# Queries stored without the diagonal of zeros, scores as one product per head over 64 rows, and a new order of the turns

## The chip, the cores and the metric

One core of a Trainium2 chip runs the whole program. The metric is the time on the device in microseconds, the median of several executions.

## What is computed

A layer of attention and a mixture-of-experts layer on `x` of 8 x 512 x 128 in float32. The attention has 16 heads of 64; queries are grouped in buckets of 8. Four heads attend to their own and the two neighbouring buckets (24 keys), twelve attend to their own bucket and to a bucket mixed by a learned sort matrix `R` (16 keys).

```python
# four local heads
dots = einsum('bnie,bnje->bnij', blq, look_around(blk))      # 8 queries x 24 keys of a bucket
local_out = einsum('bnij,bnje->bnie', softmax(dots), look_around(blv))
# twelve sorted heads
R = softmax(relu(einsum('bud,bdv->buv', feats, W)))          # 64 x 64 buckets
bk2 = concatenate([einsum('buv,bvtd->butd', R, bk), bk])     # mixed and own keys; the same for values
dots2 = einsum('buie,buje->buij', bq, bk2) * dh ** -0.5
sink_out = einsum('buij,buje->buie', softmax(dots2), bv2)
x = x + out @ w_out + b_out                                  # then layer norm, gate, experts, residual MLP
```

## The kernel before

The attention runs in four turns of two sequences each (a loop of three turns in `TURN_ORDER`, then a last one in `LAST_ORDER`), each turn in four chunks of four heads, each chunk in four units (a pair of heads, one sequence). A unit has five steps: S (scores on TensorE, then masking and maxima on VectorE), E (exponential on ScalarE), P (softmax on VectorE), T (transposes on TensorE, copied out by ScalarE), V (product with the values on TensorE, copied out by ScalarE). The other words of an order are projections and turned copies (`q.1.0`: queries of chunk 1, part 0), which go through three banks of PSUM in turn. Every engine takes its share of the steps in the order in which the words stand, so the order sets what each engine waits for. Queries of a pair of heads lie in `q_diag` with 32 columns of one head above 32 columns of the other, zeros in the other two quarters, so that one product over 128 rows yields the scores of both. The feed-forward part follows the four turns.

Of the kernel before, what the change touches and what calls it, by code (L numbers as in the profile page):

```python
# [12 lines left out]
P = 128  # L13
# [7 lines left out]
W = 8  # L21
SEQ = BUCKETS * W
TURNS = 4
TOK = 2 * SEQ
# [5 lines left out]
HALF = 32  # L30
# [62 lines left out]
def layer_norm_rows(nc, small, out, x, n, wide=PART):  # L93

    for t in range(n):
# [10 lines left out]

UNIT_STEPS = {"S": "scores", "E": "exp", "P": "softmax", "T": "to keys", "V": "values"}
TURN_ORDER = """
    S0 v.1.0 E0 v.1.1 P0 k.1.0
    S1 v.1.2 rt.1 k.1.1 T0 k.1.2 k.1.3 E1 next_norm.stats P1 v.1.3  # L110
    S2 vr.1.0 vr.1.1 V0 vr.1.2 vr.1.3 ffn_norm.x1 kn.1.0 T1 E2 kn.1.1 kn.1.2 P2
    S3 q.1.0 V1 kn.1.3 q.1.1 q.1.2 q.1.3 T2 E3 kr.1.0 kr.1.1 v.2.0 v.2.1 P3 v.2.2 kr.1.2 kr.1.3 rt.2 V2 ffn_norm.scale_y
        T3
    S4 k.2.0 k.2.1 k.2.2 V3 E4 P4 out.0.0
    S5 v.2.3 k.2.3 E5 out.0.1 P5 T4 kn.2.0 kn.2.1
    S6 kn.2.2 V4 kn.2.3 vr.2.0 vr.2.1 ffn_norm.y E6 P6 T5
    S7 vr.2.2 vr.2.3 q.2.0 V5 q.2.1 kr.2.0 kr.2.1 E7 T6 v.3.0 q.2.2 next_norm.0 kr.2.2 kr.2.3 v.3.1 q.2.3 P7 V6 v.3.2
        ffn_base rt.3 T7 ffn_norm.rows
    S8 k.3.0 at.0 E8 next_norm.1 P8 k.3.1 k.3.2 V7 k.3.3 at.1
    S9 v.3.3 out.1.0 E9 T8 kn.3.0 kn.3.1 gates P9 kn.3.2 kn.3.3 gating.shift  # L120
    S10 vr.3.0 vr.3.1 E10 P10 T9 out.1.1 V8 gating.exp vr.3.2 vr.3.3
    S11 q.3.0 kr.3.0 kr.3.1 q.3.1 E11 kr.3.2 kr.3.3 P11 T10 gating.choose q.3.2 q.3.3 xt.0 V9 xt.1
    S12 k.0.0 V10 next_x E12 v.0.0 prefix T11 next_bias v.0.1 gating.locate P12
    S13 feats.0 k.0.1 V11 out.2.0 E13 T12 P13
    S14 feats.1 out.2.1 E14 P14
    S15 v.0.2 V12 T13 q.0.0 feats.2 v.0.3 V13 gating.slots E15 q.0.1 T14 k.0.2 q.0.2 dispatch.0.4 logits.0 logits.1 P15
        T15 R.shift V14 dispatch.4.8 R.exp R.scale k.0.3 q.0.3 V15 out.3.0 out.3.1
"""
LAST_ORDER = """
    v.1.0 v.1.1 v.1.2 v.1.3 ffn_norm.x1  # L130
    S0 E0 k.1.0 P0 k.1.1
    S1 rt.1 k.1.2 T0 E1 P1 vr.1.0 vr.1.1
    S2 V0 k.1.3 vr.1.2 vr.1.3 T1 kn.1.0 E2 kn.1.1 P2 kn.1.2
    S3 kn.1.3 v.2.0 q.1.0 q.1.1 V1 E3 kr.1.0 kr.1.1 q.1.2 q.1.3 P3 T2 kr.1.2 kr.1.3 ffn_norm.scale_y v.2.1 V2 T3
    S4 k.2.0 v.2.2 E4 P4 rt.2
    S5 V3 k.2.1 k.2.2 out.0.0 E5 P5 T4 v.2.3 k.2.3
    S6 vr.2.0 vr.2.1 out.0.1 E6 ffn_norm.y T5 kn.2.0 V4 P6 vr.2.2 vr.2.3 ffn_base
    S7 kn.2.1 kn.2.2 kn.2.3 q.2.0 V5 q.2.1 kr.2.0 kr.2.1 v.3.0 q.2.2 E7 ffn_norm.rows kr.2.2 kr.2.3 T6 q.2.3 P7 v.3.1 V6
        rt.3
    S8 T7 k.3.0 E8 P8  # L140
    S9 at.0 k.3.1 k.3.2 k.3.3 at.1 v.3.2 E9 P9 V7 v.3.3 T8
    S10 kn.3.0 kn.3.1 out.1.0 gates gating.shift T9 gating.exp vr.3.0 vr.3.1 out.1.1 E10 V8 kn.3.2 kn.3.3 P10
    S11 vr.3.2 vr.3.3 V9 gating.choose T10 q.3.0 E11 kr.3.0 kr.3.1 q.3.1 q.3.2 kr.3.2 kr.3.3 P11 q.3.3 prefix
    S12 V10 E12 T11 gating.locate gating.slots P12 V11
    S13 E13 out.2.0 P13
    S14 T12 out.2.1 V12 T13 ri.0 E14 V13 ri.1 P14 dispatch.0.4
    S15 dispatch.4.8 T14 ri.2 E15 V14 P15 ri.3 ri.4 T15 out.3.0 V15 ri.5 ri.6 out.3.1 ri.7
"""


# [169 lines left out]
def attention_block(nc, ctx, x_sb, ident, vecs, w_gate, base_dram, A):  # L320


    def sb(name, cols, dt=F32):
        return ctx.enter_context(nc.sbuf_tensor(name, [P, cols], dt))
# [19 lines left out]
    KEYS = 2 * TOK + 64  # L344
    keys = sb("keys", 2 * KEYS + 2 * TOK)
    keys_loc = sb("keys_loc", 4 * PAD)
    q_diag = sb("q_diag", 4 * TOK)


    vals = [sb(f"vals{i}", 16 * 256) for i in range(2)]  # L350
# [350 lines left out]
    def _(act):  # L701
# [6 lines left out]
        def turn(it, steps, banks):  # L708
# [5 lines left out]
            for step in steps:  # L714
# [49 lines left out]
                elif kind == "rt":  # L764
                    empty(step, r_t[:, :], bank(banks, step))
                elif kind == "q":
                    c, n = step[1:]
                    full(act, banks, step)
                    if steps is FIRST and n == 0:
                        act.wait_ge(zeroed, 2)  # L770
                    src = bank(banks, step)
                    for j in range(2):
                        ins = nc.scalar.copy(view(q_diag, 64 * j, 64, n * 1024 + j * HALF, [[64, 2 * GROUPS], [1, HALF]]),  # L773
                                             src[64 * j:64 * j + 64, :].rearrange("p (g q) -> p g q", q=HALF))
                    ins.then_inc(work_act, 1)
                elif kind == "kn":
                    c, n = step[1:]
                    empty(step, k_nat[:, n * 512:n * 512 + 512], bank(banks, step))
                elif kind == "vr":
                    c, n = step[1:]  # L780
                    if c > 1 and n == 0:
                        act.wait_ge(sorted_stored, it * 192 + 64 * (c - 1))
                    empty(step, view(v_re, 0, P, n % 2 * 1024 + n // 2 * 64, [[P, W], [1, 64]]),
                          bank(banks, step).rearrange("p (t d) -> p t d", t=W))
                elif kind == "exp":
                    u = step[1]
                    n = GROUPS * (24 if u < 4 else 16)

                    act.wait_ge(shifted_ready, it * UNITS + (u + 1))
                    nc.scalar.activation(shifted[:, 0:n], shifted[:, 0:n], ACT.Exp,  # L790
                                         scale=1.0 if u < 4 else DH ** -0.5).then_inc(exped, 1)
                elif kind == "to keys":
                    u = step[1]
                    act.wait_ge(e_full, it * UNITS + (u + 1))
                    if u < 4:
                        ins = nc.scalar.copy(p_t[u % 2][0:WIDE, :], ps_e[0:WIDE, :])
                    else:
                        ins = nc.scalar.copy(p_t[u % 2][:, 0:512].rearrange("p (r q) -> p r q", r=2),  # L798
                                             ps_e[:, :].rearrange("p (r q) -> p r q", r=2)[:, :, 0:256])
                    ins.then_inc(e_done, 1)  # L800
                elif kind == "values":
                    u = step[1]
                    c, pp, b = u // 4, u // 2 % 2, u % 2
                    if u % 4 == 0 and c:
                        full(act, banks, ("out", c - 1, 1))
                    act.wait_ge(o_full, it * UNITS + (u + 1))
                    if c == 0:
                        ins = nc.scalar.copy(att_t[:, pp * TOK + b * SEQ:pp * TOK + (b + 1) * SEQ], ps_o)
                    else:
                        ins = nc.scalar.copy(view(att_t, 0, P, pp * TOK + b * SEQ, [[64, GROUPS], [HALF, 2], [1, HALF]]),  # L810
                                             view(ps_so, 0, P, 512, [[HALF, GROUPS], [512, 2], [1, HALF]]))
                    ins.then_inc(o_done, 1)

        act.wait_ge(zero_ready, 1)
        nc.scalar.copy(vals[0][:, :], zero[:, :].to_broadcast([P, 16 * 256])).then_inc(zeroed, 1)
        nc.scalar.copy(q_diag[:, :], zero[:, :].to_broadcast([P, 4 * TOK])).then_inc(zeroed, 1)
        for n in range(2):
            transposed(n)
        turn(-1, FIRST, first_banks())
# [231 lines left out]
    def _(pe):  # L1051
# [8 lines left out]
        def turn(it, steps, banks):  # L1060
# [28 lines left out]
            def scores(u):  # L1089
# [5 lines left out]
                    all_emptied([("q", c, 3), ("kr", c, 3), ("k", c, 3)])  # L1095
                if u:
                    pe.wait_ge(s_done, it * UNITS + u)
                if c == 0:
                    for g in range(GROUPS):
                        for half in range(2):  # L1100
                            n = HALF_WIDE
                            moving = view(keys_loc, 0, P, (pp * 2 + b) * PAD + g * 64 + half * 3 * W, [[1, n]])
                            o = (pp * 16 + b * 8 + g) * P + half * 64
                            last = nc.tensor.matmul(ps_s[64 * half:64 * half + 64, g * P:g * P + n], q_diag[:, o:o + 64], moving,
                                                    start=True, stop=True)
                else:
                    for pos in range(GROUPS):
                        for r in range(2):
                            g, half = pos // 2 * 2 + r, pos % 2
                            moving = view(keys, 0, P, (0 if own_first(c) else KEYS) + pp * TOK + b * 64 + g * 8 + half * 4,  # L1110
                                          [[P, W], [KEYS, 2], [1, 4]])
                            o = (pp * 16 + b * 8 + g) * P + half * 64
                            last = nc.tensor.matmul(ps_s[64 * r:64 * r + 64, pos * 64:pos * 64 + 64], q_diag[:, o:o + 64], moving,  # L1113
                                                    start=True, stop=True)
                last.then_inc(s_full, 1)

            def to_keys(u):
# [693 lines left out]
```

## Time and profile before

| what | value |
| --- | --- |
| time, median of 3 (lowest, highest) | 710.55 us (709.3, 710.64) |
| the profiled execution: its time, its span | 712.58 us, 710.8 us |
| busy: TensorE, its weight loads, VectorE, ScalarE, GpSimd | 666.1, 492.7, 448.1, 391.0, 114.2 us |
| granted TensorE clock over the span | 0.993 |
| 24 to 166 us, about one turn: TensorE, VectorE, ScalarE busy | 136.61, 98.26, 84.68 us |
| 166 to 307 us | 136.65, 99.15, 80.92 us |
| 307 to 449 us | 137.68, 99.07, 82.94 us |
| 449 to 592 us | 134.92, 93.77, 78.32 us |
| TensorE's first wait, for VectorE's normalised rows | 11.2 us |

The table is read from the profile's first part, from the times and from the view by stretches. A product in float32 that the program writes stands in the trace as two matmul records. Records overlap, since matmuls are pipelined: a group's busy time divided by its count is what one record costs, while the mean beside it is how long one record lasts.

### The profile page before, as it was taken

How to read it: one execution, taken by the hardware profiler on the slowest of the kernel's cores; microseconds unless marked ns; L12 is line 12 of the kernel's file. 1: busy time of each engine (PE TensorE's matmuls, PEld its weight loads, DVE VectorE, ACT ScalarE, POOL GpSimd, SP SyncE). 2: the span in 40 equal slices, each digit the busy share in tenths (PEclk: the TensorE clock that was granted, in tenths of full speed). 3: DMA queues.
4: the chain of work that ended last, by engine and by line, in shares of the span. 5: the costliest groups of instructions: out<-in, count | busy, mean ns of one | idle time of the engine just before them, and what ended most of it. 6: DMA issues, size and time to landing. Idle time of an engine off the chain costs nothing. (4 is left out here: it accounts for less than half of the span.)

```text
span 710.8 us, 24761 instructions
## 1 busy us (share of the span) xinstructions
PE 666.1 (94%) x10294; PEld 492.7 (69%) x10294; DVE 448.1 (63%) x1187; ACT 391.0 (55%) x691; POOL 114.2 (16%) x159
## 2 busy tenths in 40 slices
PE   3899999999999998989999999999999799999995
PEld 2567768677677776776777777767776667766774
DVE  4197776764977766649687666677765646632244
ACT  6657475644675646537656565375665247444431
POOL 8400011004001100130011002200100400405560
PEclk9999999999999999999999999999999899999999
DMA  9385252504153443032534531441524402133317
GB/s 264 70 257 144 64 141 57 155 3 107 37 145 63 120 102 109 15 93 43 138 67 116 124 87 35 115 110 58 121 73 110 151 2 94 52 117 112 110 53 243
DMA packets 86424, 72.48 MB, mean 102 GB/s; under 512 B 7558, under 2 KB 79916, under 8 KB 86188
## 3 DMA queue, kind: packets, MB, share of 16 engines
q1 hardware_dynamic: 84012, 66.10, 35.1%
q0 software_dynamic: 2304, 4.81, 2.1%
q8 instruction: 84, 1.38, 0.8%
q14 instruction: 24, 0.20, 0.1%
HBM read 27.88 MB, written 25.31 MB: 75 GB/s over the span
## 5 line engine op out<-in xcount | busy, mean ns | idle before, releaser
L712 ACT COPY hidden<-work 128x512 f32<-128x512 f32 x120 | 68.7, 587 | 74.0 <-PE work L1231 57.1
L773 ACT COPY q_diag<-work 64x512 f32<-64x512 f32 x128 | 74.3, 580 | 24.9 <-PE work L1239 23.6
L1239 PE MATMUL work<-xn_cur,w_qkv 128*128 128x512 f32 x160 | 82.7, 622 | 4.0 <-ACT xn_turned L738 3.0
L1231 PE MATMUL work<-w_qkv,xn_turned 128*128 128x256 f32 x256 | 69.2, 404 | 2.5 <-ACT xn_turned L706 1.3
L1159 PEld LDWEIGHTS ps_so<-p_t,vals 64*64 64x64 f32 x3072 | 50.4, 135 | 25.7 <-issue 24.5
L1290 PE MATMUL work<-w_out,att_t 128*128 128x128 f32 x512 | 65.2, 282 | 0.0
L1486 ACT ACTIVATE hidden<-ps_h,cols 128x512 f32<-128x512 f32 x56 | 38.0, 689 | 49.4 <-PE ps_h L1683 47.9
L1290 PEld LDWEIGHTS work<-w_out,att_t 128*128 128x128 f32 x512 | 61.3, 195 | 5.6 <-issue 4.5
L1159 PE MATMUL ps_so<-p_t,vals 64*64 64x32 f32 x3072 | 55.7, 221 | 4.1 <-issue 2.4
L1113 PEld LDWEIGHTS ps_so<-keys,q_diag 128*64 128x64 f32 x1536 | 49.4, 139 | 12.5 <-issue 9.0
L1113 PE MATMUL ps_so<-keys,q_diag 128*64 128x64 f32 x1536 | 56.1, 227 | 1.0 <-ACT q_diag L773 1.0
L1231 PEld LDWEIGHTS work<-w_qkv,xn_turned 128*128 128x128 f32 x256 | 46.0, 194 | 13.3 <-issue 5.3
L906 DVE TENSOR_TENSOR s_masked<-ps_so,mask_quad 128x512 f32<-128x512 f32 x48 | 33.1, 690 | 31.1 <-PE ps_so L1113 30.3
L1239 PE MATMUL work<-xn_turned,w_qkv 128*128 128x512 f32 x96 | 48.1, 610 | 0.1
L712 ACT COPY known_cols<-work 128x512 f32<-128x512 f32 x60 | 32.8, 588 | 27.7 <-PE work L1265 18.1
L908 DVE TENSOR_REDUCE shifted<-s_masked 128x128 f32<-128x512 f32 (+1 forms) x64 | 45.8, 715 | 2.2
L810 ACT COPY att_t<-ps_so 128x512 f32<-128x512 f32 x48 | 28.2, 588 | 34.1 <-PE ps_so L1159 31.1
L1024 DVE COPY keys<-work 128x512 f32<-128x512 f32 x48 | 30.9, 687 | 24.0 <-PE work L1277 23.7
L798 ACT COPY p_t<-ps_e 128x512 f32<-128x512 f32 x48 | 28.2, 587 | 28.7 <-PE ps_e L1130 24.8
L1035 DVE TENSOR_TENSOR x_sb<-x_sb,work 128x512 f32 (+1 forms) x32 | 22.0, 686 | 33.3 <-PE work L1290 33.2
L1239 PEld LDWEIGHTS work<-xn_cur,w_qkv 128*128 128x128 f32 x160 | 26.2, 189 | 22.3 <-issue 12.0
L502 DVE TENSOR_TENSOR p_wide<-probs,mask_quad 128x512 f32<-128x512 f32 x48 | 33.2, 692 | 9.2 <-PE ps_e L1130 7.6
(269 smaller groups left out, 1156.2 us busy)
## 6 DMA issues: line engine op xcount, KB each, us to landing
vals<-hidden SPq DMA_DIRECT2D x192, 64.0 KB
sorted_values<-known_cols SPq DMA_DIRECT2D x48, 256.0 KB, 4.1
vals<-sorted_values SPq DMA_DIRECT2D x24, 512.0 KB, 4.8
vals<-hidden SPq DMA_DIRECT2D x48, 80.0 KB
disp<-keys SPq DMA_DIRECT2D x1, 2112.0 KB, 8.8
xe_all<-disp SPq DMA_DIRECT2D x8, 264.0 KB, 4.1
x_sb<-in_x_dram SPq DMA_DIRECT2D x4, 512.0 KB, 7.3
moe<-keys SPq DMA_DIRECT2D x1, 2048.0 KB, 15.0
```

The costliest lines, as they stand in the source:

```text
L502: return nc.vector.tensor_tensor(p_wide[:, 0:GROUPS * n].rearrange("p (a m b) -> p a m b", m=shape[1], b=shape[2]), view(probs, 0, P, 0, s ...
L712: nc.scalar.copy(dst, src).then_inc(work_act, 1)
L773: ins = nc.scalar.copy(view(q_diag, 64 * j, 64, n * 1024 + j * HALF, [[64, 2 * GROUPS], [1, HALF]]), src[64 * j:64 * j + 64, :].rearrange( ...
L906: nc.vector.tensor_tensor(masked, scores, mask, ALU.mult).then_inc(s_done, 1)
L908: nc.vector.tensor_reduce(dst, src, AX_X, ALU.add).then_inc(picked, 1)
L1024: nc.vector.tensor_copy(mixed_keys(pp, b, [[P, W], [1, 64]]), bank(banks, step).rearrange("p (t q) -> p t q", t=W)).then_inc(work_dve, 1)
L1113: last = nc.tensor.matmul(ps_s[64 * r:64 * r + 64, pos * 64:pos * 64 + 64], q_diag[:, o:o + 64], moving, start=True, stop=True)
L1159: last = nc.tensor.matmul(ps_so[64 * j:64 * j + 64, 512 * (half + 1) + g * HALF:512 * (half + 1) + g * HALF + HALF], vals[c % 2][rows, o:o ...
L1231: last = nc.tensor.matmul(w[:, h * 256:h * 256 + 256], xn_turned[:, (2 * n + h) * P:(2 * n + h) * P + P], view(w_qkv, 0, P, 2048 + c * 256 ...
L1239: nc.tensor.matmul(free_bank(step, *xt(c, n)), w_qkv[:, o:o + P], tokens[:, part * 512:part * 512 + 512], start=True, stop=True).then_inc( ...
L1290: last = nc.tensor.matmul(w[:, t * P:t * P + P], att_t[:, o:o + P], w_out[:, (2 * c + pp) * D:(2 * c + pp) * D + D], start=(pp == 0), stop ...
L1486: nc.scalar.activation(h_t[i][:, c * 512:c * 512 + 512], ps_h[:, c * 512:c * 512 + 512], GELU, bias=bias(c)).then_inc(h_done, 1)
```

## The change

`q_diag` becomes `q_cols` of half the width, without zeros; ScalarE copies a bank of queries in one instruction of 128 partitions instead of two of 64, and the zeroing of `q_diag` at the start goes. Each score product over 128 rows and 64 columns of weights becomes two, one a head, over 64 rows and 32 columns, that write 32 partitions each; TensorE raises the semaphore `pe_passed` once ahead of each unit's scores. The words of both orders are laid out anew (of the last turn's order the first lines are shown).

```diff
-    S0 v.1.0 E0 v.1.1 P0 k.1.0
-    S1 v.1.2 rt.1 k.1.1 T0 k.1.2 k.1.3 E1 next_norm.stats P1 v.1.3
-    S2 vr.1.0 vr.1.1 V0 vr.1.2 vr.1.3 ffn_norm.x1 kn.1.0 T1 E2 kn.1.1 kn.1.2 P2
-    S3 q.1.0 V1 kn.1.3 q.1.1 q.1.2 q.1.3 T2 E3 kr.1.0 kr.1.1 v.2.0 v.2.1 P3 v.2.2 kr.1.2 kr.1.3 rt.2 V2 ffn_norm.scale_y
-        T3
-    S4 k.2.0 k.2.1 k.2.2 V3 E4 P4 out.0.0
-    S5 v.2.3 k.2.3 E5 out.0.1 P5 T4 kn.2.0 kn.2.1
-    S6 kn.2.2 V4 kn.2.3 vr.2.0 vr.2.1 ffn_norm.y E6 P6 T5
-    S7 vr.2.2 vr.2.3 q.2.0 V5 q.2.1 kr.2.0 kr.2.1 E7 T6 v.3.0 q.2.2 next_norm.0 kr.2.2 kr.2.3 v.3.1 q.2.3 P7 V6 v.3.2
-        ffn_base rt.3 T7 ffn_norm.rows
-    S8 k.3.0 at.0 E8 next_norm.1 P8 k.3.1 k.3.2 V7 k.3.3 at.1
-    S9 v.3.3 out.1.0 E9 T8 kn.3.0 kn.3.1 gates P9 kn.3.2 kn.3.3 gating.shift
-    S10 vr.3.0 vr.3.1 E10 P10 T9 out.1.1 V8 gating.exp vr.3.2 vr.3.3
-    S11 q.3.0 kr.3.0 kr.3.1 q.3.1 E11 kr.3.2 kr.3.3 P11 T10 gating.choose q.3.2 q.3.3 xt.0 V9 xt.1
-    S12 k.0.0 V10 next_x E12 v.0.0 prefix T11 next_bias v.0.1 gating.locate P12
-    S13 feats.0 k.0.1 V11 out.2.0 E13 T12 P13
-    S14 feats.1 out.2.1 E14 P14
-    S15 v.0.2 V12 T13 q.0.0 feats.2 v.0.3 V13 gating.slots E15 q.0.1 T14 k.0.2 q.0.2 dispatch.0.4 logits.0 logits.1 P15
-        T15 R.shift V14 dispatch.4.8 R.exp R.scale k.0.3 q.0.3 V15 out.3.0 out.3.1
+    S0 rt.1 E0 k.1.0 v.1.0 P0 k.1.1
+    S1 v.1.1 v.1.2 next_norm.stats v.1.3 T0 k.1.2 E1 vr.1.0 vr.1.1 P1 k.1.3
+    S2 ffn_norm.x1 kn.1.0 vr.1.2 vr.1.3 kn.1.1 T1 E2 P2
+    S3 kn.1.2 q.1.0 q.1.1 V0 q.1.2 kn.1.3 V1 q.1.3 T2 kr.1.0 kr.1.1 E3 v.2.0 V2 P3 v.2.1 kr.1.2 kr.1.3 rt.2 T3
+        ffn_norm.scale_y v.2.2
+    S4 k.2.0 V3 E4 v.2.3 k.2.1 ffn_norm.y k.2.2 P4 k.2.3
+    S5 ffn_base out.0.0 out.0.1 T4 E5 ffn_norm.rows vr.2.0 vr.2.1 P5 V4 kn.2.0 kn.2.1
+    S6 next_norm.0 vr.2.2 vr.2.3 T5 E6 P6 kn.2.2 kn.2.3
+    S7 V5 v.3.0 v.3.1 q.2.0 kr.2.0 kr.2.1 v.3.2 T6 q.2.1 E7 kr.2.2 kr.2.3 q.2.2 q.2.3 V6 P7
+    S8 k.3.0 at.0 E8 P8 T7 k.3.1
+    S9 at.1 k.3.2 rt.3 V7 k.3.3 T8 gates E9 v.3.3 gating.shift out.1.0 vr.3.0 vr.3.1 P9
+    S10 gating.exp kn.3.0 kn.3.1 out.1.1 E10 P10 V8 T9 kn.3.2 vr.3.2 vr.3.3 gating.choose V9 kn.3.3
+    S11 q.3.0 kr.3.0 kr.3.1 q.3.1 q.3.2 E11 next_norm.1 kr.3.2 kr.3.3 P11 T10 q.3.3 xt.0 xt.1
+    S12 prefix k.0.0 V10 gating.locate E12 k.0.1 T11 P12 k.0.2
+    S13 v.0.0 next_x v.0.1 V11 E13 T12 P13
+    S14 out.2.0 E14 out.2.1 P14 feats.0
+    S15 next_bias feats.1 gating.slots T13 V12 feats.2 v.0.2 q.0.0 q.0.1 E15 T14 dispatch.0.4 V13 v.0.3 q.0.2 logits.0
+        logits.1 P15 R.shift V14 T15 q.0.3 R.exp R.scale k.0.3 V15 out.3.0 out.3.1 dispatch.4.8
 """
 LAST_ORDER = """
-    v.1.0 v.1.1 v.1.2 v.1.3 ffn_norm.x1
-    S0 E0 k.1.0 P0 k.1.1
-    S1 rt.1 k.1.2 T0 E1 P1 vr.1.0 vr.1.1
-    S2 V0 k.1.3 vr.1.2 vr.1.3 T1 kn.1.0 E2 kn.1.1 P2 kn.1.2
-    S3 kn.1.3 v.2.0 q.1.0 q.1.1 V1 E3 kr.1.0 kr.1.1 q.1.2 q.1.3 P3 T2 kr.1.2 kr.1.3 ffn_norm.scale_y v.2.1 V2 T3
-    S4 k.2.0 v.2.2 E4 P4 rt.2
...
+    v.1.0 rt.1 v.1.1 ffn_norm.x1 v.1.2
+    S0 v.1.3 k.1.0 E0 P0
+    S1 k.1.1 vr.1.0 vr.1.1 k.1.2 k.1.3 E1 P1 T0 kn.1.0 vr.1.2 vr.1.3
+    S2 kn.1.1 T1 E2 v.2.0 kn.1.2 P2
+    S3 q.1.0 V0 q.1.1 kn.1.3 q.1.2 V1 kr.1.0 kr.1.1 E3 q.1.3 P3 T2 kr.1.2 kr.1.3 ffn_norm.scale_y v.2.1 V2 v.2.2
+    S4 T3 k.2.0 ffn_norm.y k.2.1 rt.2 E4 P4 k.2.2 V3 v.2.3 k.2.3
...
 """
 
 
@@ -344,7 +343,7 @@
     KEYS = 2 * TOK + 64
     keys = sb("keys", 2 * KEYS + 2 * TOK)
     keys_loc = sb("keys_loc", 4 * PAD)
-    q_diag = sb("q_diag", 4 * TOK)
+    q_cols = sb("q_cols", 2 * TOK)
 
 
     vals = [sb(f"vals{i}", 16 * 256) for i in range(2)]
@@ -765,14 +764,7 @@
                     empty(step, r_t[:, :], bank(banks, step))
                 elif kind == "q":
                     c, n = step[1:]
-                    full(act, banks, step)
-                    if steps is FIRST and n == 0:
-                        act.wait_ge(zeroed, 2)
-                    src = bank(banks, step)
-                    for j in range(2):
-                        ins = nc.scalar.copy(view(q_diag, 64 * j, 64, n * 1024 + j * HALF, [[64, 2 * GROUPS], [1, HALF]]),
-                                             src[64 * j:64 * j + 64, :].rearrange("p (g q) -> p g q", q=HALF))
-                    ins.then_inc(work_act, 1)
+                    empty(step, q_cols[:, n * 512:n * 512 + 512], bank(banks, step))
                 elif kind == "kn":
                     c, n = step[1:]
                     empty(step, k_nat[:, n * 512:n * 512 + 512], bank(banks, step))
@@ -813,7 +805,6 @@
 
         act.wait_ge(zero_ready, 1)
         nc.scalar.copy(vals[0][:, :], zero[:, :].to_broadcast([P, 16 * 256])).then_inc(zeroed, 1)
-        nc.scalar.copy(q_diag[:, :], zero[:, :].to_broadcast([P, 4 * TOK])).then_inc(zeroed, 1)
         for n in range(2):
             transposed(n)
         turn(-1, FIRST, first_banks())
@@ -1095,23 +1086,28 @@
                     all_emptied([("q", c, 3), ("kr", c, 3), ("k", c, 3)])
                 if u:
                     pe.wait_ge(s_done, it * UNITS + u)
+                pe.sem_inc(pe_passed, 1)
                 if c == 0:
                     for g in range(GROUPS):
                         for half in range(2):
                             n = HALF_WIDE
                             moving = view(keys_loc, 0, P, (pp * 2 + b) * PAD + g * 64 + half * 3 * W, [[1, n]])
-                            o = (pp * 16 + b * 8 + g) * P + half * 64
-                            last = nc.tensor.matmul(ps_s[64 * half:64 * half + 64, g * P:g * P + n], q_diag[:, o:o + 64], moving,
-                                                    start=True, stop=True)
+                            o = (pp * 16 + b * 8 + g) * 64 + half * HALF
+                            for j in range(2):
+                                rows, at = slice(64 * j, 64 * j + 64), 64 * half + HALF * j
+                                last = nc.tensor.matmul(ps_s[at:at + HALF, g * P:g * P + n], q_cols[rows, o:o + HALF], moving[rows, :],
+                                                        start=True, stop=True)
                 else:
                     for pos in range(GROUPS):
                         for r in range(2):
                             g, half = pos // 2 * 2 + r, pos % 2
-                            moving = view(keys, 0, P, (0 if own_first(c) else KEYS) + pp * TOK + b * 64 + g * 8 + half * 4,
-                                          [[P, W], [KEYS, 2], [1, 4]])
-                            o = (pp * 16 + b * 8 + g) * P + half * 64
-                            last = nc.tensor.matmul(ps_s[64 * r:64 * r + 64, pos * 64:pos * 64 + 64], q_diag[:, o:o + 64], moving,
-                                                    start=True, stop=True)
+                            o = (pp * 16 + b * 8 + g) * 64 + half * HALF
+                            for j in range(2):
+                                moving = view(keys, 64 * j, 64, (0 if own_first(c) else KEYS) + pp * TOK + b * 64 + g * 8 + half * 4,
+                                              [[P, W], [KEYS, 2], [1, 4]])
+                                at = 64 * r + HALF * j
+                                last = nc.tensor.matmul(ps_s[at:at + HALF, pos * 64:pos * 64 + 64], q_cols[64 * j:64 * j + 64, o:o + HALF], moving,
+                                                        start=True, stop=True)
                 last.then_inc(s_full, 1)
 
             def to_keys(u):
```

## Rows read from the trace of the kernel before

**Rows 1.** The page's costliest groups: line, operation, names, shapes, count; busy, mean; idle before.

```profile
L712 ACT COPY hidden<-work 128x512 f32<-128x512 f32 x120 | 68.7, 587 | 74.0 <-PE work L1231 57.1
L773 ACT COPY q_diag<-work 64x512 f32<-64x512 f32 x128 | 74.3, 580 | 24.9 <-PE work L1239 23.6
...
L1159 PE MATMUL ps_so<-p_t,vals 64*64 64x32 f32 x3072 | 55.7, 221 | 4.1 <-issue 2.4
...
L1113 PE MATMUL ps_so<-keys,q_diag 128*64 128x64 f32 x1536 | 56.1, 227 | 1.0 <-ACT q_diag L773 1.0
```

**Rows 2.** Groups by line with shapes apart, TensorE's matmuls, same columns.

```profile
L1277 PE MATMUL work<-r_t,hidden 64*64 64x64 f32 x1536 | 28.1, 221 | 1.2 <-DVE keys L1024 0.6 <-ACT q_diag L773 0.5
...
L1104 PE MATMUL ps_so<-keys_loc,q_diag 128*64 128x72 f32 x512 | 19.7, 229 | 7.0 <-issue 4.2 <-ACT q_diag L773 1.9 <-DVE s_masked L906 0.9
```

**Rows 3.** Busy time by stretch: stretch, length; each engine (instructions); clock, DMA share, GB/s.

```profile
24.00:166.00 142.00, 136.61 (x2303) 98.92 (x2303) 98.26 (x258) 84.68 (x157) 11.44 (x10) 1.00 0.44 116
...
449.00:592.00 143.00, 134.92 (x2348) 99.12 (x2347) 93.77 (x257) 78.32 (x146) 13.03 (x24) 0.98 0.34 91
```

More of the change, by code:

```diff
@@ L128 @@
 """
 LAST_ORDER = """
-    v.1.0 v.1.1 v.1.2 v.1.3 ffn_norm.x1
-    S0 E0 k.1.0 P0 k.1.1
-    S1 rt.1 k.1.2 T0 E1 P1 vr.1.0 vr.1.1
-    S2 V0 k.1.3 vr.1.2 vr.1.3 T1 kn.1.0 E2 kn.1.1 P2 kn.1.2
-    S3 kn.1.3 v.2.0 q.1.0 q.1.1 V1 E3 kr.1.0 kr.1.1 q.1.2 q.1.3 P3 T2 kr.1.2 kr.1.3 ffn_norm.scale_y v.2.1 V2 T3
-    S4 k.2.0 v.2.2 E4 P4 rt.2
[L136 to L147, printed above, removed]
+    v.1.0 rt.1 v.1.1 ffn_norm.x1 v.1.2
@@ new lines @@
+    S0 v.1.3 k.1.0 E0 P0
[3 more added lines that the diff above has]
+    S4 T3 k.2.0 ffn_norm.y k.2.1 rt.2 E4 P4 k.2.2 V3 v.2.3 k.2.3
+    S5 ffn_base out.0.0 E5 P5 vr.2.0 vr.2.1
+    S6 T4 vr.2.2 vr.2.3 out.0.1 E6 V4 kn.2.0 P6 kn.2.1 T5 kn.2.2
+    S7 q.2.0 kn.2.3 v.3.0 V5 E7 v.3.1 ffn_norm.rows T6 kr.2.0 kr.2.1 q.2.1 q.2.2 kr.2.2 kr.2.3 q.2.3 v.3.2 rt.3 P7
@@ new lines @@
+    S8 at.0 E8 T7 V6 P8 k.3.0 k.3.1
+    S9 k.3.2 V7 E9 out.1.0 k.3.3 v.3.3 at.1 P9
+    S10 kn.3.0 T8 vr.3.0 vr.3.1 E10 gates gating.shift out.1.1 P10
+    S11 T9 gating.exp gating.choose kn.3.1 V8 vr.3.2 vr.3.3 q.3.0 kn.3.2 V9 kn.3.3 T10 q.3.1 E11 kr.3.0 kr.3.1 P11 q.3.2
+        q.3.3 kr.3.2 kr.3.3
+    S12 E12 V10 prefix T11 gating.locate P12
+    S13 E13 V11 gating.slots P13 T12
+    S14 E14 out.2.0 out.2.1 T13 dispatch.0.4 P14 V12 ri.0
+    S15 ri.1 V13 T14 ri.2 E15 ri.3 V14 P15 ri.4 T15 dispatch.4.8 out.3.0 V15 ri.5 ri.6 out.3.1 ri.7
```

## The prediction

> TensorE bounds the four turns: it is busy in 136.61 of 142 us in one and 134.92 of 143 us in another, while ScalarE works 84.68 and 78.32 us there [rows 3]. So removed TensorE time counts fully, and removed ScalarE time counts only where TensorE waits for it.
>
> ScalarE. 128 half copies of 580 ns, 74.3 us, become 64 copies of 128 partitions; at the 587 ns of such a copy that is 37.6 us, so about 36.7 us of ScalarE work goes [rows 1]. The 3.6 us zeroing of the diagonal at the start goes too, but TensorE's first wait there is for VectorE, so I count nothing.
>
> TensorE. The scores in the mixed chunks are 1536 records costing 56.1 us, 36.5 ns each [rows 1]. They become 3072 records over 64 rows and 32 columns. Products of 64 rows whose tiles alternate by row half already cost 55.7/3072 = 18.1 ns [rows 1] and 28.1/1536 = 18.3 ns [rows 2]. At that rate the new scores cost 56 us: no change. The local scores, 19.7 us for 512 records [rows 2], become 1024, 19 to 21 us. So TensorE's own work moves by about one us.
>
> What is left is TensorE's idle time, 5.4 and 8.1 us in the two turns shown, about 22 us over all four [rows 3], and short stalls that pipelined records hide. With 9 us less ScalarE work a turn, banks come free earlier, and the local scores' 7.0 us of idle time, part of it behind the query copies, can shrink [rows 2]. The new order must not open other waits. I take 2 us a turn, 8 us in all.
>
> The strongest way to the other side: tiles 32 columns wide overlap less than those 64 wide, so that a record costs 24 ns and not 18; 4096 records then add some 24 us, less the 8 gained, and the time is about 727 us.
>
> I predict 702.5 us, with a range of 690 to 721 us. Faster by over 0.2%: 0.62; within 0.2%: 0.10; slower: 0.28.

## The result, and the profile after

The change makes the kernel slower.

| what | before | after |
| --- | --- | --- |
| time, median (lowest, highest), 4 runs each | 710.6 us (709.3, 712.21) | 725.87 us (721.06, 730.02) |
| ratio, 95% interval | | 1.0206 (1.0157 to 1.0254) |
| profiled execution: time, span | 712.58, 710.8 us | 721.06, 719.3 us |
| spans and mean granted clock of the four runs after | | 719.3 at 0.991, 723.9 at 0.986, 724.4 at 0.979, 728.3 at 0.978 |

The profiled execution after is the fastest of its four, so the profile shows 8.5 us of the 15.3 us. First the engines' busy time and the queue that brings instructions, on the page of after (queue: packets, MB, share); before, that queue had 84 packets, 1.38 MB.

```profile
PE 667.6 (93%) x12342; PEld 490.5 (68%) x12342; DVE 442.4 (61%) x1187; ACT 346.3 (48%) x626; POOL 112.4 (16%) x159
...
q8 instruction: 101, 1.65, 0.9%
```

The page's costliest groups of after, which answer to [rows 1]:

```profile
L711 ACT COPY hidden<-work 128x512 f32<-128x512 f32 x120 | 69.4, 588 | 60.4 <-PE work L1227 38.6
...
L1109 PE MATMUL ps_so<-keys,q_cols 64*32 64x64 f32 x3072 | 56.1, 222 | 6.9 <-issue 6.6
...
L1155 PE MATMUL ps_so<-p_t,vals 64*64 64x32 f32 x3072 | 56.2, 222 | 4.4 <-issue 3.5
...
L711 ACT COPY q_cols<-work 128x512 f32<-128x512 f32 x64 | 37.5, 586 | 41.0 <-PE work L1235 41.0
```

And TensorE's groups of after with shapes apart, which answer to [rows 2]:

```profile
L1273 PE MATMUL work<-r_t,hidden 64*64 64x64 f32 x1536 | 28.8, 221 | 1.8 <-issue 1.8
...
L1098 PE MATMUL ps_so<-keys_loc,q_cols 64*32 64x72 f32 x1024 | 19.4, 224 | 4.4 <-issue 3.6 <-ACT q_cols L711 0.8
```

The work came out as costed: the query copies fell from 74.3 to 37.5 us, 3072 score records cost the same 56.1 us as 1536 did (18.3 ns each), the local ones 19.4 us. TensorE's busy time moved by 1.5 us. Its idle time (span less busy time) did not go down: it rose from 44.7 to 51.7 us.

Busy time by stretch shows where the span grew. For each kernel the first row is the three turns of the loop (from the first scores to the last turn's first projection of values), the second the last turn; columns as in [rows 3]. Before:

```profile
35.16:453.68 418.52, 406.07 (x7192) 300.82 (x7192) 297.87 (x773) 242.97 (x451) 39.35 (x36) 1.00 0.38 98
453.68:587.24 133.56, 126.75 (x2301) 93.42 (x2302) 85.82 (x223) 72.37 (x134) 11.00 (x12) 0.97 0.34 88
```

After:

```profile
35.22:459.66 424.44, 405.82 (x8728) 299.09 (x8728) 292.15 (x773) 211.92 (x403) 38.67 (x36) 1.00 0.37 96
459.66:595.94 136.28, 127.37 (x2814) 92.15 (x2814) 85.63 (x223) 64.41 (x122) 10.50 (x12) 0.97 0.34 90
```

The loop is 5.9 us longer, the last turn 2.7 us, and what grew is TensorE's idle time: 12.45 to 18.62 us and 6.81 to 8.91 us. TensorE's waits in the kernel after (line, what ended the wait, total, times, longest):

```profile
PE ps_so L1109 <- issue: 6.6, 6, 2.7
PE ps_so L1098 <- issue: 3.6, 2, 2.1
PE ps_so L1155 <- issue: 3.5, 3, 1.4
PE work L1244 <- DVE r_blk L872: 2.7, 1, 2.7
PE work L1261 <- DVE x_sb L1026: 2.5, 3, 0.8
PE work L1227 <- ACT hidden L711: 2.4, 1, 2.4
PE work L1273 <- issue: 1.8, 3, 0.8
```

And of TensorE's waits in the kernel before, those of the same two kinds:

```profile
PE ps_so L1104 <- issue: 4.2, 2, 2.5
...
PE ps_so L1159 <- issue: 2.4, 2, 2.1
...
PE ps_e L1130 <- issue: 1.1, 1, 1.1
...
PE work L1248 <- ACT hidden L712: 0.6, 1, 0.6
```

Two kinds stand there. Three are waits for another engine that the new order opened: `rt.1` right behind S0 waits for the sort matrix (2.7 us, against 0.6 us before for another bank), `vr.2` behind `out.0.1` for a bank that VectorE empties late (2.5 us), the last turn's start for ScalarE's copy (2.4 us). The "issue" rows are stops for which the profile shows nothing that TensorE waits for: 15.5 us in all after, 7.7 us before. The two of L1098, 3.6 us, at the starts of turns, stood there before too (4.2 us); the others rose from 3.5 to 11.9 us. The timeline of TensorE after, at two of them (start, length, line, shapes, count, idle before):

```profile
90.79 0.67 PE L1109 MATMUL ps_so<-keys,q_cols 64*32 64x64 f32 x34
91.39 1.01 PE L1155 MATMUL ps_so<-p_t,vals 64*64 64x32 f32 x54
93.83 0.41 PE L1155 MATMUL ps_so<-p_t,vals 64*64 64x32 f32 x10 [1.43 <-issue]
94.17 2.00 PE L1227 MATMUL work<-w_qkv,xn_turned 128*128 128x256 f32 x8
```

```profile
103.57 1.14 PE L1155 MATMUL ps_so<-p_t,vals 64*64 64x32 f32 x64
104.67 0.44 PE L1109 MATMUL ps_so<-keys,q_cols 64*32 64x64 f32 x17
105.48 0.87 PE L1109 MATMUL ps_so<-keys,q_cols 64*32 64x64 f32 x47 [0.37 <-issue]
```

The unit of 64 records stops after its 54th, or its 17th, with no wait between two records. They are the words `S7 V5` and `V6 P7 S8` of the new order: on TensorE two groups of small tiles now stand side by side. The trace's packet records say what came ahead of the stops' ends. Take every interval over 0.2 us between the starts of two neighbouring records of one group of small tiles (at most 72 columns), where a record costs 0.02 to 0.04 us otherwise and no wait lies between: the kernel after has 14 (13.7 us), the kernel before 2 (2.6 us), and 13 of the 14 end 1.2 to 1.6 us after an instruction packet (16 KB on queue q8) has ended. This is read here as TensorE having run out of instructions. Six of the 14, 5.6 us, lie at the two places shown, in each of the three turns of the loop.

### The profile page after: what moved, and what is told of

It reads as the page before. It is cut to its first block and busy times, and to the rows that moved or that the text cites. A ratio compares the mean times of both kernels' runs of the same rounds, so it can differ in the third digit from the quotient of the medians.

```text
span 719.3 us, 28863 instructions
## 1 busy us (share of the span) xinstructions
PE 667.6 (93%) x12342; PEld 490.5 (68%) x12342; DVE 442.4 (61%) x1187; ACT 346.3 (48%) x626; POOL 112.4 (16%) x159
## 3 DMA queue, kind: packets, MB, share of 16 engines
q8 instruction: 101, 1.65, 0.9%
## 5 line engine op out<-in xcount | busy, mean ns | idle before, releaser
L1109 PEld LDWEIGHTS ps_so<-keys,q_cols 64*32 64x32 f32 x3072 | 47.3, 109 | 25.6 <-issue 25.0
L1109 PE MATMUL ps_so<-keys,q_cols 64*32 64x64 f32 x3072 | 56.1, 222 | 6.9 <-issue 6.6
L1286 PE MATMUL work<-w_out,att_t 128*128 128x128 f32 x512 | 62.4, 278 | 0.0
L1286 PEld LDWEIGHTS work<-w_out,att_t 128*128 128x128 f32 x512 | 59.3, 192 | 2.5 <-issue 1.5
L711 ACT COPY q_cols<-work 128x512 f32<-128x512 f32 x64 | 37.5, 586 | 41.0 <-PE work L1235 41.0
L1235 PE MATMUL work<-xn_turned,w_qkv 128*128 128x512 f32 x96 | 49.6, 613 | 0.0
L802 ACT COPY att_t<-ps_so 128x512 f32<-128x512 f32 x48 | 28.2, 587 | 40.6 <-PE ps_so L1155 35.3
L782 ACT ACTIVATE shifted<-shifted 128x128 f32<-128x128 f32 (+1 forms) x64 | 20.9, 326 | 39.1 <-DVE shifted L906 39.1
L790 ACT COPY p_t<-ps_e 128x512 f32<-128x512 f32 x48 | 28.2, 588 | 20.7 <-PE ps_e L1126 20.6
L1473 POOL DMA_INDIRECT moe<-eo,xe_all x32 | 31.2, 975 | 44.2 <-DVE eo L1605 36.6
```

Of the source, the lines that this page charges most:

```text
L711: nc.scalar.copy(dst, src).then_inc(work_act, 1)
L1109: last = nc.tensor.matmul(ps_s[at:at + HALF, pos * 64:pos * 64 + 64], q_cols[64 * j:64 * j + 64, o:o + HALF], moving, start=True, stop=True)
L1235: nc.tensor.matmul(free_bank(step, *xt(c, n)), w_qkv[:, o:o + P], tokens[:, part * 512:part * 512 + 512], start=True, stop=True).then_inc( ...
L1286: last = nc.tensor.matmul(w[:, t * P:t * P + P], att_t[:, o:o + P], w_out[:, (2 * c + pp) * D:(2 * c + pp) * D + D], start=(pp == 0), stop ...
L1473: nc.gpsimd.indirect_dma_start(out=moe[:, :], out_offset=bass.IndirectOffsetOnAxis(ap=view(xe_all, 0, P, (4 * e + j) * ROW + D, [[1, 1]]). ...
```

## The experiments

The first theory, A, was that the doubled records starve TensorE of instructions whatever the order; its rival, B, that the new order is what costs. "Stops" below are the intervals in the middle of groups counted above. The first four runs cross the order with the products. Medians of before beside them: 710.73 us (first four) and 711.15 us (last two).

**All of the change but the orders.**

```diff
-TURN_ORDER, LAST_ORDER of the change
+TURN_ORDER, LAST_ORDER of before
```

> The change with the two orders of before put back: queries without zeros, one copy a bank, scores as 64-row products (4096 records instead of 2048), old order of the turns. Theory A, TensorE runs out of instructions: its instruction packets (16 KB on queue q8) rise from 84 to 101, and in runs of short tiled records it stands still in the middle of a group with nothing to wait for (13.5 us of such intervals in the changed kernel, 2.7 us before). It does not need the new order, so this kernel is slower than before, 715 to 730 us, with 6 us or more of such intervals. Theory B, the new order opens waits (for r_blk, x_sb, hidden): with the old order they go and ScalarE's gain is left, 702 to 709 us.

Measured: 708.23 us median of ten, ratio 0.9971 (0.9932 to 1.001). The packets (101) and the stops (8.1 us, read from the longest of the ten executions) rose as A says, and the time came out as B says. A falls as the main cause: with the same instructions in the old order the time is that of the kernel before, as far as can be measured.

**The orders alone.**

```diff
-TURN_ORDER, LAST_ORDER of before
+TURN_ORDER, LAST_ORDER of the change
```

> The kernel before with nothing but the two new orders: q_diag, two half copies a bank, 2048 score records. Theory A: the supply of instructions is as before (84 packets), so under 4 us of waits in the middle of groups and a time of 707 to 715 us. Theory B: the new order is what costs, 718 to 728 us.

Measured: 727.52 us, ratio 1.0268 (1.0196 to 1.0339), with 84 packets and 3.3 us of stops, about as few as before (2.6 us). The order alone, with before's copies and products, does as much harm as the whole change. Not all of it is what the change suffers: with the long half copies this order also waits for them, as the waits of this kernel show.

```profile
PE ps_so L1112 <- ACT q_diag L772: 3.5, 6, 0.7
PE work L1247 <- DVE r_blk L880: 2.9, 1, 2.9
PE work L1276 <- ACT q_diag L772: 2.7, 5, 0.6
PE work L1230 <- ACT hidden L711: 2.5, 1, 2.5
PE work L1264 <- DVE x_sb L1034: 2.2, 3, 0.8
PE ps_so L1103 <- ACT q_diag L772: 1.9, 1, 1.9
```

**The new order, half the records.** One product over all 128 rows in place of a pair; the scores of the two heads are then summed.

```diff
-                            for j in range(2):
-                                ... q_cols[rows, o:o + HALF], moving[rows, :]
+                            ... q_cols[:, o:o + 64], moving
```

> The changed kernel with each pair of score products written as one product over 128 rows and 64 columns of the same query buffer, so the two heads of a pair are summed together and the scores are other values; copies, order, semaphores and the columns streamed stay, only the number of records falls back from 4096 to 2048. Theory A: the waits in the middle of groups fall to under 4 us, packets to 84, and the time to 700 to 710 us, 15 us or more below the changed kernel. Theory B: the order is unchanged, so it stays at 718 us or more.

Measured: 718.89 us, ratio 1.012 (1.0067 to 1.0173). That is what B expected, but 7.0 us below the changed kernel, and the stops fall from 13.7 to 6.4 us. In the new order the records do cost.

**The old order, half the records.**

> As the kernel just before, but with the two orders of before: against the kernel before, only ScalarE's 128 half copies become 64 copies (and the zeroing goes); scores are summed over the two heads of a pair, other values. It prices the 36.7 us of ScalarE work alone. Both theories: 702 to 710 us; under theory A the difference to the split products in the same old order, 10 us or more, is the price of the records; under theory B that difference is under 2 us.

Measured: 706.34 us, ratio 0.9939 (0.9913 to 0.9964); 1.7 us of stops. So ScalarE's shorter copies (with the zeroing gone) are worth 4.4 us, and splitting the products costs 1.9 us in the old order, which is not clear of the noise, against 7.0 us in the new one. The stops rise by about as much in both, by 6.4 and 7.3 us. Its score records cost what they did before:

```profile
L1106 PE MATMUL ps_so<-keys,q_cols 128*64 128x64 f32 x1536 | 56.1, 227 | 0.5 <-ACT q_cols L712 0.5
```

**The changed kernel, four words moved.**

```diff
-    S0 rt.1 E0 k.1.0 v.1.0 P0 k.1.1
-    S1 v.1.1 v.1.2 next_norm.stats
+    S0 E0 k.1.0 v.1.0 P0 k.1.1
+    S1 v.1.1 rt.1 v.1.2 next_norm.stats
...
-    ... P4 k.2.3
-    S5 ffn_base out.0.0 out.0.1 T4
+    ... P4 out.0.0 k.2.3
+    out.0.1 S5 ffn_base T4
...
-    ... feats.2 v.0.2 q.0.0 q.0.1 E15 T14 dispatch.0.4 V13 v.0.3 q.0.2
+    ... feats.2 v.0.2 v.0.3 q.0.0 q.0.1 E15 T14 dispatch.0.4 V13 q.0.2
```

> The changed kernel with four words of the loop's order moved: rt.1 behind the first values of chunk 1 (its wait for r_blk, 2.7 us), out.0.0 and out.0.1 ahead of S5 (vr.2 waits 0.8 us a turn for a bank that VectorE empties only after the masking of S5, 2.5 us in all), v.0.3 next to v.0.2 (so that the local values land earlier; TensorE's 2.4 us wait at the start of the last turn, behind ScalarE that waits for them). The number of instructions is as in the changed kernel. Theory B1, these waits of TensorE for other engines are what the new order costs: they go, and with them 5 us or more, 714 to 721 us. Theory B2, the new order costs by runs of tiled records that empty TensorE's instructions, and by the clock that falls behind such stops: the named waits go, the stops in the middle of groups stay at 10 us or more, and the time stays at 721 to 727 us.

Measured: 718.72 us median of seven, ratio 1.0096 (1.0064 to 1.0128): 7.2 us below the changed kernel, as B1 expects. The waits for `r_blk` (the sort matrix), and for `x_sb` ahead of `vr.2`, are gone, the last turn's wait is 0.2 us; a wait of 1.6 us for `keys` is new. The stops stayed, 14.1 us. The waits of this kernel:

```profile
PE ps_so L1109 <- issue: 5.9, 4, 2.4
PE ps_so L1098 <- issue: 4.1, 2, 2.1
PE ps_so L1155 <- issue: 4.0, 3, 1.4
PE work L1227 <- ACT keys L711: 2.3, 2, 1.6
...
PE work L1227 <- ACT hidden L711: 0.2, 1, 0.2
```

**The changed kernel, the last turn's order put back.**

```diff
-LAST_ORDER of the change
+LAST_ORDER of before
```

> The changed kernel with the order of the last turn put back, the loop's order new. By the profiles of the full-row products in both orders the three turns of the loop lost 5.2 us to the new order and the last turn 4.9 us. If the cost lies in both, this kernel comes out between the two, 713 to 721 us, and its last turn some 5 us shorter than the changed kernel's; if it lies in the loop alone, 722 us or more; if in the last turn alone, 711 us or less.

Measured: 724.84 us, ratio 1.017 (1.0116 to 1.0224), and the last turn as long as in the changed kernel (135.9 and 136.3 us). The expectation that both orders cost falls: the loop's order has nearly all of it. The 4.9 us that it took from one pair of profiles for the last turn do not show here. The wait at the start of the last turn stayed (2.0 us): it is the loop's order that sets it.

## Why the prediction was wrong

The forecast was 702.5 us; 725.87 us were measured, against 710.6 us before.

**The cause is the new order of the turns.** The change has three parts, and the runs price them one on top of the other. ScalarE's shorter query copies alone, with one score product per pair of heads and the old order, took 706.34 us against 710.73 us: 4.4 us gained. The score products split by head on top of that, still in the old order, took 708.23 us: 1.9 us back, which is not clear of the noise. The new orders on top of that took 725.87 us: 17.6 us lost. The new orders alone on the kernel before took 727.52 us: 16.8 us lost. Nearly all of it comes from the order of the loop: with the last turn's order put back, the time was still 724.84 us.

**What the order costs.** It leaves TensorE, which bounds the turns, without work for longer. In the two kernels with one product per pair of heads and the short copies, which differ in the order alone, TensorE's idle time is 37.1 us with the old order and 46.8 us with the new one, and their medians lie 12.6 us apart. In the changed kernel this has two parts. First, the order puts steps ahead of what they need. TensorE waited 2.7 us for the sort matrix, 2.5 us over three turns for a bank that VectorE empties behind a unit's masking, and 2.4 us at the start of the last turn. With four words of the loop's order moved for these three waits the kernel took 718.72 us, 7.2 us less. Second, about 10 us are left against the old order, and what they are made of stays open. In this part the traces show two things that no run took away alone. The stops in the middle of groups of small tiles (over 0.2 us from one record to the next without a wait), most of which end shortly after an instruction packet has arrived, come to 14.1 us in that kernel and to 8.1 us with the old order. And the granted clock is lower: span times one minus the mean granted clock, averaged over each kernel's runs, is 9.0 us with the four words moved, 6.4 us with the old order, 12.0 us in the changed kernel and 6.9 us before. As an estimate from these, some 5 of the 15 us are clock. It is a rough one: of the changed kernel's four runs the longest has 0.978 and the shortest 0.991, but the two between, 723.9 us at 0.986 and 724.4 us at 0.979, do not follow it.

The number of instructions matters in the new order: going from one product per pair of heads to two costs 7.0 us there, and 1.9 us in the old one. The stops rise with it in both, from 6.4 to 13.7 us and from 1.7 to 8.1 us, so their sum is not the time that they cost, and that the 7.0 us are the stops is not shown. Nor does the order need them to do harm: put alone on the kernel before, it lost its 16.8 us with 3.3 us of stops against 2.6 us, while the waits of TensorE that the profile puts down to another engine rose from 28.2 to 37.3 us. That the stops come from small-tile groups standing side by side (scores of unit 7 then values of unit 5, values of unit 6 then scores of unit 8) is read from the timeline for six of the 14 and was not tried by itself.

Point by point:

- *TensorE bounds the turns, so ScalarE's saving counts only where TensorE waits for it.* Held: 36.8 us of ScalarE work went, and with the old order and unsplit products 4.4 us of time.
- *The new score products cost what the old ones did, since a tile of 64 rows costs about 18 ns a record.* Held: 3072 records in 56.1 us, 18.3 ns each; the local ones 19.4 us where 19 to 21 us were forecast. The busy time of the group stayed and its count doubled.
- *Two microseconds a turn, 8 us in all, from idle time and hidden stalls.* Too much: with the old order the copies alone gained 4.4 us, and copies and split products together 2.5 us (710.73 to 708.23 us), not clear of the noise. With the new order nothing of it is left: TensorE's idle time rose from 44.7 to 51.7 us.
- *The new order must not open other waits.* This is the step that failed. It was written as a condition, given no price and no part of the range, though both orders were in the diff and every engine works its steps in that order. What the runs put in its place is 17.6 us, of which moving four words gave 7.2 us back.
- *The strongest way to the other side: records of 24 ns, 727 us.* The time came out near that, for another reason; the records kept to 18.3 ns.
- What the prediction did not count is what it takes to bring the instructions. TensorE's records rose by a fifth, from 10,294 to 12,342 matmuls with as many weight loads, and the busy time of a group cannot show that.

## What to carry to other kernels

A change of lengths and a change of order are two changes: price them apart, and read from the diff which step now stands directly behind the one that makes its input, or in front of the one that frees its bank. Where an in-order engine is the bound, also count its instructions and see which groups of short ones stand side by side; a stop that the profile calls "issue" in the middle of a group, at the same step of every turn, is to be laid beside the times of the instruction packets.

## What the runs showed of the hardware

TensorE can outrun its instructions, as these traces are best read. Matmuls and weight loads together are 20,588 for 84 packets before, about 245 a packet, and the 2048 more matmuls of the change with as many loads came with 17 more packets; as an estimate, at 18.3 ns for a matmul with its load a packet lasts about 2.2 us of small tiles. In the changed kernel a packet took 1.05 us on average, and 13 stops in the middle of groups ended 1.2 to 1.6 us behind a packet's end, so the time from a packet's start to its use, 2.3 to 2.7 us, is no shorter than the packet lasts. The Trainium skill, "Runtime: NRT & Kernel Launch", section "Instruction fetch mechanics", says that an engine's sequencer fetches its instructions by a DMA queue of its own in blocks of 16 KiB, and that this is hidden because instructions are issued more slowly than they arrive. The block size agrees with this trace (1.65 MB in 101 packets); that it is hidden holds for most packets here but not for all, if the 13 stops behind packets are read as above.

Behind idle time TensorE also ran slower for a while. The longest stop, in the last turn after, by the timeline, and the clock behind it and ahead of it, by stretches:

```profile
563.77 0.30 PE L1109 MATMUL ps_so<-keys,q_cols 64*32 64x64 f32 x4
566.74 1.92 PE L1109 MATMUL ps_so<-keys,q_cols 64*32 64x64 f32 x60 [2.67 <-issue]
```

```profile
567.00:573.00 6.00, 6.00 (x197) 5.47 (x189) 3.96 (x19) 1.27 (x3) 0.27 (x2) 0.50 0.21 80
...
555.00:564.00 9.00, 7.56 (x282) 5.40 (x281) 5.73 (x12) 2.04 (x5) 0.00 (x0) 1.00 0.58 161
```

TensorE stood for 2.67 us after having stood for 1.44 us a little earlier, and from 567 to 573 us the granted clock was 0.50, the lower of its two levels (1.2 GHz): 60 score records then took 1.92 us, where 64 took 1.10 us before the stop. The kernel before has such a stretch in its last turn too, around a stop of 2.1 us. The 12 us in which it lies, first before and then after, show the same mean clock, 0.72, so between these two executions it is no cost of the change:

```profile
552.00:564.00 12.00, 8.30 (x210) 7.83 (x205) 7.34 (x27) 2.27 (x5) 5.23 (x7) 0.72 0.55 194
```

```profile
564.00:576.00 12.00, 9.34 (x226) 8.74 (x223) 8.76 (x32) 2.54 (x6) 2.66 (x4) 0.72 0.41 149
```

Two products on the two halves of the rows that write the same bank of PSUM one behind the other cost no more than others: the split scores do so at 18.3 ns a record, and the products that mix the keys, on two halves of the rows as well, write two banks in turn at 28.8/1536 = 18.8 ns. The Trainium skill, "TensorEngine Tiling (Array Packing)", section "Restrictions and Gotchas", says that different row tiles cannot use one PSUM bank at the same time; no price for it shows in these rows.
